# Attention step of a two-layer tower: alternating row and score matmuls, another bank for the second turn of the maxima, and three value runs instead of two

## What was changed

Three things change in the attention step. The turn of the second four maxima goes through `sm[1]` in place of `sm[0]`, on TensorE as on VectorE; with it the wait for that turn moves from the first chunk of rows (m == 0) of the next head to the second (m == 1). The chunks of rows and scores alternate strictly from chunk 2 on, rows first. The values of blocks 0 to 7 are taken in three runs (0 to 4, 5 and 6, 7) in place of two (0 to 5, 6 and 7): the first stands ahead of row chunk 2, the second behind score chunk 7, the third at the end. The first turn of the maxima stands behind score chunk 5 in place of 6.

```diff
@@ max_rows (VectorE)
-                dve.tensor_tensor(to, (pj[0], sm[0])[half][at, 0:P].unsqueeze(1).broadcast_to([QT, QT, P]), diagonal, ALU.mult).then_inc(max_row_ready[half], 1)
+                dve.tensor_tensor(to, (pj[0], sm[1])[half][at, 0:P].unsqueeze(1).broadcast_to([QT, QT, P]), diagonal, ALU.mult).then_inc(max_row_ready[half], 1)
@@ score_rows (TensorE)
-                if m == 0 and n:
+                if m == 1 and n:
                     pe.wait_ge(max_row_ready[1], n)
@@ turn_maxima (TensorE)
-                pe.transpose((pj[0], sm[0])[half][0:end, 0:P], max_cols[half][:], ident[:]).then_inc(max_turned[half], 1)
+                pe.transpose((pj[0], sm[1])[half][0:end, 0:P], max_cols[half][:], ident[:]).then_inc(max_turned[half], 1)
@@ tensor_step (TensorE)
                 scores(n, 0)
                 rows(1)
                 scores(n, 1)
-                scores(n, 2)
-                rows(2)
-                scores(n, 3)
-                weighed(0, 6)
-                rows(3)
-                scores(n, 4)
-                rows(4)
-                scores(n, 5)
-                rows(5)
-                scores(n, 6)
-                if n + 1 < HEADS:
-                    turn_maxima(n + 1, 0)
-                scores(n, 7)
-                rows(6)
-                scores(n, 8)
-                rows(7)
-                scores(n, 9)
-                rows(8)
-                scores(n, 10)
-                rows(9)
-                scores(n, 11)
-                rows(10)
-                rows(11)
-                weighed(6, TB)
+                weighed(0, 5)
+                for c in range(2, NS):
+                    rows(c)
+                    scores(n, c)
+                    if c == 5 and n + 1 < HEADS:
+                        turn_maxima(n + 1, 0)
+                    if c == 7:
+                        weighed(5, 7)
+                weighed(7, TB)
                 if n + 1 < HEADS:
                     turn_maxima(n + 1, 1)
```

## The computation

```python
scale = Dk ** (-0.5)
qkv = x @ W_in + b_in
qkv = qkv.reshape(B, L, H, 3 * Dk)
q, k, v = jnp.split(qkv, 3, axis=-1)
attn = jnp.einsum('bihd,bjhd->bijh', q, k) * scale
mask = jnp.tril(jnp.ones((L, L), dtype=x.dtype))[None, :, :, None]
attn = attn * mask - NEG * (1.0 - mask)
attn = jax.nn.softmax(attn, axis=2)
res = jnp.einsum('bijh,bjhd->bihd', attn, v)
```

## Baseline

| | before |
|---|---|
| median of 3 runs | 688.29 us (687.63 to 688.41) |
| profiled execution, its own time | 688.14 us |
| span of the profiled execution | 686.4 us |
| TensorE busy | 603.6 us (88%) |
| VectorE busy | 328.4 us (48%) |
| ScalarE busy | 267.6 us (39%) |
| GpSimd busy | 150.5 us (22%) |

### Its profile

The page is one execution under the profiler, slowest core; times in us unless marked ns, Lnnn a source line. Parts: engine busy times, 40 slices in busy tenths (PEclk is TensorE's granted clock), DMA queues, the critical chain, the costliest instruction groups (busy, mean ns, idle before and its releaser), DMA issues.

```text
span 686.4 us, 14285 instructions
## 1 busy us (share of the span) xinstructions
PE 603.6 (88%) x5525; PEld 503.7 (73%) x5525; DVE 328.4 (48%) x1026; ACT 267.6 (39%) x490; POOL 150.5 (22%) x230
## 2 busy tenths in 40 slices
PE   3477799999999989898978799999956999999997
PEld 2355577777767767677957688889754899899997
DVE  2446666666666666641567322222388543122222
ACT  2144644444444444433334244444114444433331
POOL 9960121111211111113016112111102100121110
PEclk9868999999999999999999899999996999999999
DMA  5134454544444444600000010100100001010101
GB/s 177 55 88 105 101 112 108 117 108 115 100 93 98 93 94 94 154 2 17 1 1 1 25 37 31 31 31 32 32 32 0 1 1 32 18 45 31 58 19 32
DMA packets 26986, 39.82 MB, mean 58 GB/s; under 512 B 5081, under 2 KB 18145, under 8 KB 26882
## 3 DMA queue, kind: packets, MB, share of 16 engines
q1 hardware_dynamic: 26932, 39.07, 23.0%
HBM read 12.84 MB, written 1.05 MB: 20 GB/s over the span
## 4 chain that ended last, share of the span: by engine, by line
PE 72%; DVE 14%; POOL 6%; ACT 4%; issue 3%; DVEq 0%; POOLq 0%; ACTq 0%
PE bank L1350 18%; PE bank L1208 11%; PE bank L1112 7%; PE bank L1114 6%; PE bank L1113 6%; PE bank L1167 5%; PE bank L1193 5%; PE bank L1489 4%; POOL arena_r L503 3%; PE bank L1194 3%; DVE max_part L837 2%; DVE arena L835 2%; DVE arena_r L849 2%; DVE ln L795 1%; PE bank L1299 1%
## 5 line engine op out<-in xcount | busy, mean ns | idle before, releaser
L1350 PE MATMUL bank<-w,arena 128*128 128x128 f32 (+1 forms) x1088 | 144.7, 278 | 5.6 <-DVE arena L989 4.9
L1350 PEld LDWEIGHTS bank<-w,arena 128*128 128x128 f32 (+1 forms) x1088 | 135.7, 187 | 18.6 <-DVE arena L989 5.5
L835 DVE CUSTOM_DVE_ANT_0 arena<-bank,arena 128x128 f32<-128x128 f32 (+3 forms) x128 | 62.9, 491 | 63.5 <-PE bank L1167 53.6
L1167 PE MATMUL bank<-arena_r 128*128 128x512 f32 (+1 forms) x192 | 73.3, 383 | 13.7 <-DVE arena_r L849 8.9
L1193 PE MATMUL bank<-arena_r 128*128 128x512 f32 x192 | 76.6, 399 | 7.2 <-ACT arena L677 3.8
L720 ACT ACTIVATE arena<-bank,b 128x512 f32<-128x512 f32 (+2 forms) x96 | 51.6, 546 | 72.8 <-PE bank L1114 72.7
L677 ACT ACTIVATE arena<-bank 128x512 f32<-128x512 f32 (+3 forms) x120 | 55.2, 470 | 37.7 <-PE bank L1194 31.5
L989 DVE SCALAR_TENSOR_TENSOR arena<-bank,wsel_f,arena 128x128 f32<-128x128 f32 (+1 forms) x72 | 25.1, 350 | 88.9 <-PE bank L1350 88.5
L1194 PE MATMUL bank<-arena_r 128*128 128x512 f32 x192 | 66.6, 347 | 0.0
L720 ACT ACTIVATE arena<-bank 128x512 f32<-128x512 f32 x64 | 38.2, 597 | 62.1 <-PE bank L1114 61.3
L1167 PEld LDWEIGHTS bank<-arena_r 128*128 128x128 f32 x192 | 36.3, 189 | 32.9 <-issue 14.6
(11 more groups left out here) (199 smaller groups left out, 1090.3 us busy)
## 6 DMA issues: line engine op xcount, KB each, us to landing
arena_r<-arena SPq DMA_DIRECT2D x80, 256.0 KB, 4.5
arena_r<-qk_lo SPq DMA_DIRECT2D x16, 256.0 KB, 5.6
w<-in_w_f SPq DMA_DIRECT2D x16, 256.0 KB, 2.9
w<-in_w_g SPq DMA_DIRECT2D x16, 256.0 KB, 2.9
inverse<-in_inverse SPq DMA_DIRECT2D x1, 896.0 KB
fwd_pair<-in_fwd_pair SPq DMA_DIRECT2D x1, 768.0 KB
w_head<-in_w_qk SPq DMA_DIRECT2D x8, 64.0 KB, 4.2
hidden<-h SPq DMA_DIRECT2D x1, 512.0 KB, 3.2
```

Source lines behind the costliest of these rows:

```text
L835: dve.tensor_tensor_reduce(masked_rows[:, 0:width], sm[m % 2][:, 0:width], mask_w[:, HALF - width:], 1.0, -3.0e38, ALU.add, ALU.max, to).t ...
L1167: pe.matmul(sm[m % 2][:, 0:cols], query_hh[b][:, P * j:P * (j + 1)], key_hl[b][:, HALF * c:HALF * c + cols], start=True, stop=True).then_i ...
L1350: mm = pe.matmul(bank[2 + k % RING[layer]][0:rows, 0:D], hid[:, c, P * t:P * t + rows], w2[i][:, c, :], start=(c == 0), stop=(c == FC - 1))
```

## A guess before measuring

VectorE was taken to pace the step's second half, with neither engine full. Its waits netted 1.4 us a step, 19.6 us over fourteen steps, trimmed to 17.5 off 688.3: 670.8 us, range 666.5 to 678.

## Timing with the edit

Run time went down by 2.5%.

| | before | changed |
|---|---|---|
| median | 688.35 us (687.63 to 689.04, 4 runs) | 670.46 us (669.05 to 674.26, 4 runs) |
| profiled execution, its own time | 688.14 us | 674.26 us |
| span of the profiled execution | 686.4 us | 672.5 us |
| a middle attention step | 15.84 us | 14.57 us |
| first second turn to last second turn (15 steps) | 235.75 us | 217.30 us |

The changed kernel takes 0.9752 of the time (95% interval 0.9716 to 0.9788), 17.9 us less. The gain lies wholly in the attention steps: 18.45 us over the 15 of them. The spans of the two profiled executions differ by only 13.9 us, mainly because the code behind the attention, which the change doesn't touch, happened to take 369.88 us in the changed kernel's against 366.51 us, at a mean granted clock of 0.95 against 0.96.

The account below looks back on a forecast made before the run.

Parts of the forecast that it names:

- A middle step was to lose 1.4 us: Middle attention step of 15.84 us: four shrinking VectorE waits, less one new wait, net 1.4 us gained a step.
- VectorE paces the step: Second half of the step: VectorE sets its pace; work stays the same, only waits move, and four VectorE waits shrink.
- the first row chunk 0.45 us: First row chunk no longer waits for the turned maxima; its reduction's wait falls from 0.54 to about 0.1: 0.45 us gained.
- all the rest 0.95 us net: Gains at the division 0.75, behind the 84-matmul run 0.95, small waits 0.3, against about 1.05 lost ahead of chunk 8.
- for the division: Division's 0.86 us wait for the last value run: run shrinks from 60 matmuls to 32, ending before last maximum; 0.75 gained.
- behind the first run: VectorE's 2.05 us behind the 84-matmul run fall to about 1.1, as it becomes 60 long and starts earlier; 0.95 gained.
- small waits around the next row chunks: Small waits around row chunks 2 and 3 give 0.3 us.
- the new wait behind the middle run: New middle run of 52 matmuls (about 1.7 us) starves VectorE ahead of chunk 8: about 1.05 us lost.
- its 19.6: Fourteen steps at 1.4 us, 19.6 us, less some for first and last and alternating 256-wide matmuls: 17.5 us off.
- The way to a slower kernel: Both runs starve VectorE fully, 2.0 and 1.7 us; each step takes 0.3 us more, about 692.5 us; slower 0.04.
- The transfers: Transfers of the next heads have slack, since they only must land by the next step; no size given.

## Looking back

### Why the prediction was right in its sum, and which of its terms were mis-sized

**The outcome.** 670.8 us were forecast, in a range of 666.5 to 678; 670.46 us were measured, from 688.35. A middle step was to lose 1.4 us of 15.84 and lost 1.27 (to 14.57).

**The main cause, the other bank for the second turn.** In the kernel before, TensorE held back the first row chunk of the next head until VectorE had copied the turned maxima out of the same bank, and stood still: 1.02 us from the start of the projection matmul ahead of it to that of the row chunk, where 0.23 us is the pace. VectorE came to this copy only after a division that waited for the last value run; whether the copy put ahead of the division would have gained as much wasn't tried. With the turn in the other bank only row chunk 1 has to wait for that copy, and by then it is done. This part alone took the kernel from 688.7 to 678.53 us and the step from 15.84 to 14.99 us; taking it out of the changed kernel gave 682.53 us and 15.44 us. So it is worth 0.85 to 0.87 us of the 1.27 us a step, whatever the order around it. The Trainium skill, page "PSUM — Partial Sum Buffer", section "Engine vs sequencer instructions", says that matmuls start and complete in program order; the trace agrees: the second half of the projection, which stands behind the row chunk and shows no wait of its own, follows the first half by 1.21 us in the kernel before (224.00 to 225.21) and by 0.35 us in the changed one (212.03 to 212.38).

**The second cause, order and runs, 0.42 us a step.** Score chunk 2 no longer stands still for the exponential of score chunk 0, since 1.90 us of value matmuls lie between (0.40 us less); the last two row chunks hardly find VectorE behind any more (1.14 us, now 0.65); many small gaps together give 0.25 us; against this come 0.47 us in which row chunk 5 waits for chunk 3 to be reduced, 0.15 us for a further value run and 0.1 us ahead of it. With the first run put back behind score chunk 3 the step was 14.74 us (672.55 us in all), with the middle and last run joined 14.71 us (674.1 us). If these two parts, 0.17 and 0.14 us, simply add up, which wasn't tested, about 0.1 us is left for the rest of the order, which wasn't tried alone.

**The step of the prediction that failed: VectorE paces the step, so the sum goes by VectorE's waits.** The forecast counted waits of VectorE that would shrink. It gave the first row chunk 0.45 us (VectorE's wait there went from 0.54 to 0.03), while the bank was worth 0.85 us; and it gave all the rest 0.95 us net, which was worth 0.42. With the bank alone changed, VectorE's waits did hold the whole gain, but in two places: 0.54 to 0.03 us at row chunk 0 and 0.43 to 0.08 at row chunk 1. The forecast gave the bank only the first. As an engine's work is the same before and after, its waits, if all of them are counted, must add up to the change of the step whichever engine is chosen; a list that leaves some out misprices the parts. The other terms were also off: for the division 0.75 us was forecast and 0.59 measured (0.86 to 0.27); behind the first run 0.95 and 0.52 (2.05 to 1.53); small waits around the next row chunks 0.3 and about 0.6; the new wait behind the middle run 1.05 and 1.36 us on average. These five measured terms make 0.9 us; the other 0.4 of the 1.27 us came from small waits that the forecast didn't name. Last, the forecast took 2.1 us off its 19.6 for the first and last steps and for narrower matmuls, without a working; the traces show 18.45 us over all fifteen. That the total came within 0.4 us is therefore luck in good part: the errors nearly cancelled.

**What paces the changed step.** Neither engine alone. With 16 of the last 32 value matmuls left out (0.5 us of TensorE work) the step went from 14.57 to 14.49 us and the turn waited for the last maxima. With the four unmasked chunks reduced over 128 columns (1.5 us less VectorE work) it went to 14.46 us and VectorE waited for TensorE. The last value run and the last maxima arrive at the turn within about 0.1 us of each other. Taking from both at once wasn't tried.

**The way to a slower kernel.** The forecast named one: that VectorE starves for the full length of the first and the middle value run, and that this eats the gain. VectorE did wait 1.5 and 1.4 us there, but TensorE was at work meanwhile, and only what TensorE then had to wait for VectorE was lost: 0.47 us ahead of row chunk 5 after the first run, and no more than 0.1 us at a row chunk after the middle one. With the middle and last run joined VectorE waited 1.79 us in a single place, and the step was 0.14 us longer.

**The transfers** of the next head had slack, as forecast: row chunk 0 starts at the pace of the queue, although the step is 1.27 us shorter.

### What to carry to other kernels

When a bank is borrowed for a small transposed result between two rounds, borrow the one whose next regular use comes last, not first: an in-order TensorE queue puts everything behind the borrowed bank's wait. Price a reordering by start-to-start distances on the engine whose queue is fullest (0.23 us is the pace here, 1.02 the loss), and use the other engine's waits as a cross-check, all of them counted. When a value run must go somewhere, put it where the next matmul would wait anyway, and expect that part of what you gain comes back as the next wait in the ring (0.22 of 0.40 us here).

The Trainium skill, page "Perfetto Trace Analysis", section "Matmuls", advises to rotate independent groups of matmuls through different PSUM banks, so that emptying one overlaps the next. The trace agrees for the turn: with another bank than row chunk 0's, that chunk starts at 212.26 us while the copy of the turn runs from 212.21 to 212.91 us.

### What the runs showed of the hardware

A matmul that was held up cost about 0.1 us more than the wait. The profile prints no idle time for this in the matmuls' own rows; it shows in the rows of the weight loads (PEld). Two neighbours in the changed kernel, row chunk 4, whose bank had only just been emptied, and score chunk 4 behind it:

```profile
217.10 0.19 PEld L1167 LDWEIGHTS bank<-arena_r 128*128 128x128 f32 x1 [0.16 <-DVE max_cols L835]
217.10 0.50 PE L1167 MATMUL bank<-arena_r 128*128 128x512 f32 x1
...
217.22 0.19 PEld L1193 LDWEIGHTS bank<-arena_r 128*128 128x128 f32 x1
...
217.44 0.39 PE L1193 MATMUL bank<-arena_r 128*128 128x512 f32 x1
...
217.67 0.40 PE L1194 MATMUL bank<-arena_r 128*128 128x512 f32 x1
```

The weights of score chunk 4 were loaded 0.22 us ahead of its matmul, and the next matmul followed after the usual 0.23 us. The weight load of row chunk 4 starts together with its matmul, and the next matmul followed only after 0.34 us. The same pair of equal starts stands at the first matmul of the middle value run (220.58 us) and at the row chunk behind that run (222.24 and 222.25 us, 0.34 us to the next). That the late weight load is what costs the 0.1 us is read from these rows; no run varied it alone.

The 144 value matmuls of a head took 4.50 us in two runs and 4.65 us in three. At a granted clock of 1.00 most middle steps of one kernel agree within 0.04 us; one or two in each kernel, the thirteenth above all, are longer (14.92 us in the changed kernel and 16.20 in the one before, where VectorE was later than usual with row chunk 9), for a cause that stays open. So effects of 0.1 us a step are plain in the steps, while the medians, with up to 5.2 us between the runs of one kernel, can't tell them apart.
